# GpSimd's last eight scatter pairs are issued in two runs of four, with additions 42 to 48 behind them

### What does this kernel compute?

```python
gout = xt @ Wg.T
topv, topi = jax.lax.top_k(gout, K)          # K = 2 of 8 experts
w = jax.nn.softmax(topv, axis=-1)
comb = jnp.einsum('tke,tk->te', jax.nn.one_hot(topi, E, dtype=x.dtype), w)
g = jnp.einsum('th,efh->etf', xt, W1) + b1[:, None, :]
v = jnp.einsum('th,efh->etf', xt, W2) + b2[:, None, :]
h = jax.nn.silu(g) * v
eo = jnp.einsum('etf,ehf->eth', h, W3) + b3[:, None, :]
out = jnp.einsum('eth,te->th', eo, comb)
...
x = x + gb * ffn(h)
```

### What does the change do?

Four scatters (7, 0..3) now stand together ahead of additions 40 and 41, and the other four (7, 4..7) together behind them; additions 42 to 48 follow. Nothing else is different.

```diff
             add_out(39)
             scatter(7, 0)
-            add_out(40)
             scatter(7, 1)
-            add_out(41)
             scatter(7, 2)
             scatter(7, 3)
-            add_out(42)
+            add_out(40)
+            add_out(41)
             second_weight(7)
             scatter(7, 4)
+            scatter(7, 5)
+            scatter(7, 6)
+            scatter(7, 7)
+            add_out(42)
             add_out(43)
-            scatter(7, 5)
             add_out(44)
-            scatter(7, 6)
             add_out(45)
-            scatter(7, 7)
             add_out(46)
             add_out(47)
             add_out(48)
```

### What did one profiled run look like?

The page is one execution under the profiler, slowest core; times in us unless marked ns, Lnnn a source line. Parts: engine busy times, 40 slices in busy tenths (PEclk is TensorE's granted clock), DMA queues, the critical chain, the costliest instruction groups (busy, mean ns, idle before and its releaser), DMA issues. The chain is left out here.

```text
span 797.7 us, 13769 instructions
## 1 busy us (share of the span) xinstructions
PE 658.3 (83%) x3713; PEld 509.8 (64%) x3713; DVE 560.9 (70%) x1643; ACT 515.4 (65%) x1223; POOL 464.3 (58%) x366
## 2 busy tenths in 40 slices
PE   3778798699879999999999999999967736588773
PEld 2447466467657776877787788768955625466652
DVE  3848949986897998899899978989864262033331
ACT  3896886985698899799969986797523311123220
POOL 2013023327155468866885886688787677467765
PEclk9889999887789999999999999999998687599997
DMA  4020001112013374566446443746665677688863
GB/s 145 21 60 1 1 27 34 48 49 79 7 60 117 92 212 88 114 160 167 113 107 181 110 104 83 207 125 145 135 143 129 159 187 147 169 185 185 195 140 29
DMA packets 81371, 88.91 MB, mean 111 GB/s; under 512 B 7360, under 2 KB 67792, under 8 KB 81296
## 3 DMA queue, kind: packets, MB, share of 16 engines
q1 hardware_dynamic: 54624, 61.42, 27.3%
q0 software_dynamic: 26672, 26.62, 18.6%
HBM read 54.55 MB, written 33.46 MB: 110 GB/s over the span
## 5 line engine op out<-in xcount | busy, mean ns | idle before, releaser
L653 POOL DMA_INDIRECT out<-xs x100 | 162.1, 1621 | 66.7 <-issue 31.7
L623 POOL DMA_INDIRECT rows<-payload,pos x128 | 132.1, 1032 | 81.1 <-DVE pos L1922 42.1
L1730 DVE SCALAR_TENSOR_TENSOR xbc<-T,table,xbc 128x511 f32<-128x511 f32 (+2 forms) x192 | 142.3, 746 | 11.6 <-ACT xbc L978 7.0
L1981 DVE SCALAR_TENSOR_TENSOR hid<-FV,wt,sg 128x256 f32<-128x256 f32 x142 | 61.9, 477 | 67.3 <-ACT sg L1027 43.9
L1034 ACT ACTIVATE xt<-FX 128x256 f32<-128x256 f32 x71 | 27.2, 382 | 110.8 <-PE FX L2614 105.1
L2467 PE MATMUL T<-h,win 128*128 128x512 f32 x128 | 76.3, 687 | 18.0 <-DVE xbc L1730 14.8
L1027 ACT ACTIVATE sg<-FG,wt 128x256 f32<-128x256 f32 x142 | 59.5, 473 | 44.5 <-PE FG L2624 44.3
L2624 PE MATMUL FG<-xt,wt 128*128 128x256 f32 x284 | 80.6, 409 | 7.3 <-ACT sg L1027 2.8
L2637 PE MATMUL FX<-wt,hid 128*128 128x128 f32 x568 | 79.4, 285 | 1.7 <-DVE hid L1981 1.7
L2624 PE MATMUL FV<-xt,wt 128*128 128x256 f32 x284 | 79.3, 404 | 1.2 <-DVE hid L1981 1.1
L1009 ACT ACTIVATE mda<-table,da 128x128 f32<-128x128 f32 x256 | 78.1, 402 | 2.6 <-DVE da L1723 2.6
(11 more groups left out here) (223 smaller groups left out, 1413.2 us busy)
## 6 DMA issues: line engine op xcount, KB each, us to landing
wt<-in_wt SPq DMA_DIRECT2D x71, 386.0 KB, 3.8
xs<-rows SPq DMA_DIRECT2D x50, 258.0 KB, 3.9
x<-in_x SPq DMA_DIRECT2D x8, 512.0 KB, 4.3
out<-x SPq DMA_DIRECT2D x8, 512.0 KB, 3.3
rows<-pad SPq DMA_DIRECT2D x8, 258.0 KB, 4.5
rows<-payload,pos POOLq DMA_INDIRECT x128, 2.8
mda<-rows SPq DMA_DIRECT2D x7, 258.0 KB, 3.7
decay<-rows SPq DMA_DIRECT2D x7, 258.0 KB, 3.9
```

The costliest lines, as they stand in the source:

```text
L623: pool.indirect_dma_start(d["rows"], bass.IndirectOffsetOnAxis(ap=pos[:, k, n:n + 1], axis=0), payload[:, n, :], None).then_inc(scattered, 16)
L653: pool.indirect_dma_start(d["out"], bass.IndirectOffsetOnAxis(ap=rows_of(t)[:, c, PAY - 1:PAY].bitcast(U32), axis=0), rows_of(t)[:, c, 0:D ...
L1730: last = nc.vector.scalar_tensor_tensor(out=xbc[:, t, k, tap:L], in0=T[:, k, 0:L - tap], scalar=w, in1=xbc[:, t, k, tap:L], op0=ALU.mult, ...
L1981: last = nc.vector.scalar_tensor_tensor(out=hid[:, t % 2, f, :], in0=FV[:, f * TR:(f + 1) * TR], scalar=wt[:, t % WR, B12 + FT + f:B12 + F ...
```

### What were the times without the change?

| | |
|---|---|
| median of 3 runs | 793.94 us |
| the profiled execution | 799.52 us, span 797.7 us |
| busy: PE / DVE / ACT / POOL | 658.3 / 560.9 / 515.4 / 464.3 us |
| POOL additions (L653) | 142 in the run, 100 of them grouped as out<-xs at 1621 ns |
| POOL scatters (L623) | 128 at 1032 ns |

### What was expected?

The prediction took GpSimd's queue of additions to bound the kernel: bare additions cost 17.4 us, catching up gives back 5.4 us, in sum +12 us on 793.94 us, so 806 us, range 800 to 811 us.

### What happened to the run time?

The edit cost 0.85% of the run time.

The changed kernel takes 800.27 us (median of 11 runs, 799.06 to 807.11) against 795.1 us for the kernel before (11 runs, 788.98 to 798.04). The ratio is 1.0085, with a 95% interval of 1.0061 to 1.0108, so it is slower by about 7 us. Every ratio in this document is against runs of the kernel before from the same batch, whose median was 795.1 us here and 791.69 us in the batch of the experiments; medians of different batches are not subtracted from each other. The profiled execution of the changed kernel took 800.27 us, its span 798.5 us.

What follows compares the result with a forecast made beforehand.

Steps and rivals of the forecast that it cites:

- the stall of TensorE goes away without the end gaining: TensorE at tile 49: most of its 10.59 us stall on the rows goes away, but the additions set the end.
- The bare wait of 7.9 us per addition: GpSimd, additions 42 to 48 without scatters between: 7.9 us each, so addition 49 starts 17.4 us later.
- The catching up at 3.95 us per addition: GpSimd, additions 49 to 70: about 3.95 us each, 83 us instead of 88.35, giving back 5.4 us.
- The way to the other side: Landings between 42 and 48 quick enough, TensorE's removed stall reaches the end: 784 us; chance of faster 0.03.

### Why the prediction held, and which term was mis-sized

**What made the kernel slower.** An addition, which accumulates one tile into the output in DRAM, waits for the landing of the one before it as long as its tile is below 50. In the kernel before, GpSimd issued scatters in all of these waits between additions 40 and 46. In the changed kernel the scatters stand together, and the seven waits between additions 42 and 49 pass with nothing to do. Addition 49 therefore begins 80.9 us after the last pair's first scatter instead of 71.0 us (80.4 and 68.2 us in a second pair of traces), and from there to the end the queue of additions is the limit. With six of these waits taken away, by sending additions 43, 45 and 47 into an array of their own, the changed kernel took 783.81 us, 0.9911 of the time of the kernel before, where it takes 1.0085 of it with them; the same edit left the kernel before unchanged (ratio 1.0002).

**That the stall of TensorE goes away without the end gaining.** Right. TensorE's wait of 10.59 us for tile 49's rows shrank to 0.80 us for something else, and TensorE ended 25.0 us before the end of the span instead of 11.1 us. A second trace of the changed kernel shows how far it is from the end: there TensorE was done at 766.7 us, 6.8 us earlier than in the first (773.5 us), and the spans were 799.4 and 798.5 us. The prediction counted from the times of the additions alone. It did not say that in the kernel before TensorE's last tiles set the end, so that its starting point moves with TensorE.

**The bare wait of 7.9 us per addition: the term that was mis-sized.** The prediction took the mean of three steps from one trace and put addition 49 17.4 us later. In the changed kernel the seven steps from 42 to 49 took 50.13 us, 7.2 us each (49.3 us, 7.0 each, in its second trace), and the step from 40 to 41 took 5.9 us. Seven steps of 7.9 us would be 55.3 us, so that is 55.3 - 50.1 = 5.2 us and 2.0 us less than forecast, and addition 49 came 10.0 us later than in the trace the sum was made from (12.2 us by the second pair of traces). The reason the steps are shorter was not found; single bare steps run from 5.8 to 8.9 us over the traces. Hence +12 us forecast and about +7 us measured. The time, 800.27 us, lies 0.3 us inside the range of 800 to 811 us, and the forecast's base of 793.94 us was itself 1.2 us below the later median: that it fell inside is in part luck.

The landing makes up most of such a step: 3.8 to 4.9 us of idle stand between the first four bare additions, while their two issues take 3.7 us. From issue to landing the additions took 3.2 us at the least and 3.5 us in the median from 655 us on in the changed kernel, and 4.1 us in the median of the bare ones (to 710 us). The Trainium skill ("DMA: Bandwidth & Descriptors", Anatomy of one DMA) says that the fixed cost of a DMA issued by GpSimd, about 2.0 us, is mostly the confirmation that the last byte has landed, longest where the target is HBM, the DRAM of this kernel. The direction agrees, since it is the landing and not the issue that the queue waits for. The size does not, as the 3.2 us show, and the measurement decides here; how much of it is the confirmation no run shows.

**The catching up at 3.95 us per addition.** The size came true, the reason only in part. The prediction let each addition wait for the one two before, at half of a bare step: 21 additions were to take 83 us, and they took 82.3 and 83.2 us. But half of the measured bare step is 3.6 us, less than the 3.71 us that two issues take. In the two traces 14 and 15 of the 21 steps took just these 3.71 to 3.72 us, and the other 7 and 6 took 3.8 to 5.3 us each. So the queue was bound by its issues, with a few waits of some other length, and the match with 83 us is in part luck. The 5.4 us that this was to give back came from one trace (88.35 us); the second trace of the kernel before needs 84.7 us, so it is 1.5 to 6.1 us.

**The way to the other side, a removed stall that reaches the end.** It did not happen, but it was a real possibility with one more condition: it is what the changed order gives once six of the waits are gone (783.81 us against 789.98 us for the old order under the same edit). The condition is that additions need not wait for the one before.

**What the forecast did not look at.** It took one trace of the kernel before for the kernel. That trace was a slow sample: its execution took 799.52 us, longer than all 42 timed ones of that kernel (786.37 to 798.04 us), and behind the first scatter it took 167.2 us, against 160.7 us in a second. In both, TensorE's chain sets the end, and after its stall TensorE stays at the lower granted clock for different times. The two stretches from 660 to 700 us of the kernel before, the first trace,

```profile
660.00:700.00 40.00, 24.84 (x103) 19.39 (x102) 7.43 (x20) 6.63 (x17) 21.73 (x17) 0.65 0.70 160
```

and the second,

```profile
660.00:700.00 40.00, 24.16 (x127) 18.61 (x126) 9.98 (x27) 8.22 (x21) 23.86 (x18) 0.83 0.68 157
```

show a granted clock of 0.65 and 0.83, and 103 and 127 matmuls in nearly the same busy time (the second trace is some 6 us further on in its work). The groups of four matmuls into FG tell when it rose. In the first trace they still took 2.05 us at 691.13 us, and the first short one began at 698.04 us, 15 us after tile 49's first matmul (682.87 us). In the second trace they took 1.10 us at 684.53 us, 8 us after it (676.76 us). That is about the ratio of 1.2 to 2.4 GHz.

```profile
691.13 2.05 PE L2624 MATMUL FG<-xt,wt 128*128 128x256 f32 x4 [1.29 <-ACT sg L1027]
```

```profile
684.53 1.10 PE L2624 MATMUL FG<-xt,wt 128*128 128x256 f32 x4 [1.29 <-ACT sg L1027]
```

The first of these is the kernel before's first trace, the second its second trace. From tile 49's first matmul on, the same work took 20.1 us at a mean clock of 0.63 in the first trace and 16.7 us at 0.82 in the second, which is 3.4 of the 6.5 us between them; the last scatter gives 0.8 us more, and the rest stays open. The changed kernel's end hangs on additions and not on this clock: in its second trace the clock rose 8 us earlier than in its first, and behind the first scatter the two took 172.0 and 171.7 us.

### What carries over to other kernels?

- In a queue that runs in order, work placed in another item's wait is nearly free, and taking it out buys nothing there: here a step from one addition to the next with two scatter issues in between took 6.4 to 7.5 us in the two traces of the kernel before (additions 43 to 46), while the same step without scatters took 5.8 to 8.9 us. Before you pull work forward, look at what fills the gaps that it leaves.
- A stall of the busiest engine that goes away counts only if no other queue is within that many microseconds of the end. Compare when each engine's last work is done. In the kernel before, the last additions ended 11 us behind TensorE's last matmul, which is only the time of their own last steps, so this queue had nothing to spare. In the first pair of traces it lost 10.0 us up to addition 49 and caught up 6.1 us, and the end came 4.5 us later, whatever TensorE gained.
- Take a wait's length, and the baseline itself, from two traces where the forecast is a difference of 1%.

### What did the runs show of the hardware?

- The same pair of indirect additions into DRAM, 128 rows of 512 bytes each, let the next dependent pair start after 5.9 to 8.9 us in one execution of the changed kernel (its second trace). Where the next one was independent it started after 3.7 us, at 0.30 us of idle between issues.
- With the waits gone, the DMA engines' busy share from 660 to 700 us was 0.86, against 0.73 and 0.80 in two traces of the changed kernel, and TensorE's busy time there was 31.3 us against 31.7 and 32.2 us: this much traffic beside it cost TensorE nothing that can be seen.
- After a stall of about 10 us TensorE ran at the lower granted clock for 15 us in one execution of the kernel before and for at most 8 us in another (0.63 and 0.82 in the mean over the same work). And the kernel whose end hangs on TensorE spread over 788.98 to 798.04 us, while the changed one stayed within 799.06 to 803.87 us in 10 of 11 runs (the eleventh took 807.11 us). That the clock makes the spread was not tested.
